# The steady-state loops of a fused two-layer graph-attention kernel: written out pass by pass, or one body with a hardware loop

## The chip, the cores and the metric

The kernel runs on one core of a Trainium2 chip (trn2). Its time is the device time in microseconds (us) of one execution. The core has five engines with an instruction stream each: PE (TensorE, matmuls; its weight loads are shown as PEld), DVE (VectorE), ACT (ScalarE), POOL (GpSimd) and SP (SyncE, which here only issues DMAs). Each stream is read by a sequencer of the engine. The streams meet only at semaphores.

## The reference

Sixteen graphs of 512 nodes with 256 features pass through two masked attention layers of one head (called L0 and L1 below, "L" slots in the code) and then through one masked attention layer of eight heads ("H" slots), each with a residual and a layer norm. Cut to what matters:

```python
# x: (16, 512, 256), adj: (16, 512, 512) of 0 and 1
for k in range(2):                                    # slots ("L", k, graph)
    q, kk = x @ Wq[k].T + bq[k], x @ Wk[k].T + bk[k]  # 128 wide
    scores = where(adj == 0, -1e10, q @ kk.T / sqrt(128))
    ctx = (softmax(scores) with masked places 0) @ x @ Wc[k].T
    x = layer_norm(x + ctx) * ln_g[k] + ln_b[k]
q, k, v = x @ Wq + bq, x @ Wk + bk, x @ Wv + bv       # 8 heads of 32, slots ("H", 0..7, graph)
scores = where(adj == 0, -inf, q @ k.T / sqrt(32)) per head
y = concat(softmax(scores) @ v) @ Wo + bo + x
out = layer_norm(y) * gamma + beta
```

## The kernel before

A **slot** is one attention matrix of 512 x 512: layer 0 or 1 of a graph, or one head of its third layer. A slot has four **tiles** of 128 rows. A graph has ten slots, so a pass over one graph has 40 tiles, and the kernel has 640.

A tile goes through the engines like this: PE computes its scores into a PSUM bank (`ps_s`, L762 or L768); DVE adds the mask and finds the row minimum of the negated scores (L1017, writes `masked_s` and `nm_l`/`nm_h`); ACT takes the exponential (L928, writes `probs` and the row sums); PE transposes it (L789, four transposes into `ps_t`); ACT or DVE copies it out (L934, L1024), and for an L slot DVE also writes the low part (L1052). PE computes scores four tiles ahead of the tile that it transposes, DVE masks three ahead, ACT exponentiates two ahead.

Between tiles PE does **jobs**: the products that feed and use the attention matrices (`QK`, `XW`, `AV` of the L slots, `QH`, `V`, `OG`, `WO` of the H slots), with their parts on ACT and DVE. The tables `PRO_BLOCKS`, `LOOP_JOBS` and `TAIL_JOBS` say behind which tile each half of a job runs and in which of three PSUM banks (`ps_j`). A `block` object turns a table into lists; `occupy` notes which job last held each bank, and PE's `bank` waits until that job's result was read.

Each engine has a `walk` that goes through a block tile by tile, and `program(walk)` calls it for four prologue blocks, then for the steady state with index `i`, then for the tail block. In the steady state one pass `i` does slots H3 to H7 of graph `i`, H0 to H2 of graph `i+1` and both L slots of graph `i+2`; there are 14 passes (`LOOPS`). SP and POOL have loops of their own over `range(LOOPS - 1)`, 13 passes each. `before_loop_body(i)` gives what is in the banks when pass `i` begins: for pass 0 that which the prologue left there, later that of pass `i-1`.

Every wait in a pass is for a semaphore value that grows with `i`, for example `NT * q + r + 1` with `q = 7 + 10 * i`. As `i` is a Python integer, all these values are constants in the instructions, and so are the DRAM addresses of the three loads of SP (L449, L465) and of POOL's store (L690). One pass of the code has 194 calls of `wait_ge` on PE, 171 on DVE, 134 on ACT, 39 on SP and 21 on POOL. Counted as different values of one semaphore formula they are at least 106 on PE, 75 on DVE, 53 on ACT, 17 on SP and 10 on POOL. `early(b, n)` is true only for Python integers below `n`; `settle` (L331) puts a semaphore instruction behind a wait.

The functions that the change touches, and what they are called from:

Of the kernel before, what the change touches and what calls it, by code (L numbers as in the profile page):

```python
# [22 lines left out]
LOOPS = NB - 2  # L23
# [7 lines left out]
LOOP_JOBS = [  # L31
    ("AV", (1, 2), "i+1", 1, (0, 0, 1, 1)),
    ("N", None, "i+1", 1, (4,)),
    ("M", None, "i+2", 0, (0,)),
    ("OG", (1, 0), "i", 0, (3, 5, 7)),
    ("R", None, "i", 0, (3,)),
    ("M", None, "i+2", 1, (5,)),
    ("QK", (0, 2), "i+2", 0, (2, 4)),
    ("XW", (2, 0), "i+2", 0, (8, 10)),
# [64 lines left out]
def graph_attention(nc, x, adj, l0, l1, out):  # L104
# [8 lines left out]
    with ctx:  # L113
# [148 lines left out]
        def slots_before(i):  # L262

            return sum(len(slots) for _, slots, _, _ in PRO_BLOCKS) + len(LOOP_SLOTS) * i
# [62 lines left out]
        def early(count, n):  # L327

            return isinstance(count, int) and count < n
# [4 lines left out]
            eng.sem_inc(waits_passed, 1)  # L334


        def program(walk):

            q, last = 0, {}
            for n, (ahead, slots, pre, jobs) in enumerate(PRO_BLOCKS):  # L340
                after = ("H", 3, 0) if n == len(PRO_BLOCKS) - 1 else None
                b_ = block(q, slots, pre=pre, jobs=jobs, last=last, after=after, at=q * NT - PRO_TILES, ahead=ahead,
                           prev=PRO_BLOCKS[n - 1][1][-1] if n else None)
                walk(b_)
                q += len(slots)
                last = b_.in_bank
            from_prologue = last

            def named(rows, i):
                graph_of = {"i": i, "i+1": i + 1, "i+2": i + 2}  # L350
                return [tuple(graph_of.get(v, v) if isinstance(v, str) else v for v in row) for row in rows]

            def before_loop_body(i):

                if i == 0:
                    return from_prologue
                return {bank: occupants for bank, occupants in block(0, (), jobs=named(LOOP_JOBS, i - 1)).in_bank.items()}

            for i in range(LOOPS):
                walk(block(slots_before(i), named(LOOP_SLOTS, i), jobs=named(LOOP_JOBS, i),  # L360
                           last=before_loop_body(i), before=True, after=("H", 3, i + 1), prev=("L", 1, i + 1)))
            i = LOOPS
            walk(block(slots_before(i), named(TAIL_SLOTS, i), jobs=named(TAIL_JOBS, i),
                       last=before_loop_body(i), before=True, prev=("L", 1, i + 1)))
# [78 lines left out]
        def _(sp):  # L443
            def load_adj(b, h):

                if not early(b, 2):
                    sp.wait_ge(mask0_ready, 2 * b + h)
                    settle(sp)
                sp.dma_start(adj_tile(b, h), adj_v[b][:, 2 * h:2 * h + 2]).then_inc(adj_loaded(b, h)[0], 16)  # L449
# [123 lines left out]
            turn_x2(0)  # L573
            stack_parts(0, 0, 0)
            stack_parts(1, 0, 0)
            for i in range(LOOPS - 1):
                q0 = slots_before(i)
                load_adj(i + 2, 0)
                turn_x(i + 2, 0)
                load_adj(i + 2, 1)  # L580
                turn_x2(i + 1)
                stack_parts(0, i + 1, (q0 + 1) * NT)
                load_x(i + 3)
                copy_maskh(i + 1, (q0 + 5) * NT, 1)
                turn_x(i + 2, 1)
                copy_mask1(i + 2)
                stack_parts(1, i + 1, (q0 + 6) * NT)
            i, q0 = LOOPS - 1, slots_before(LOOPS - 1)
# [22 lines left out]
        def _(pool):  # L611
# [96 lines left out]
            pool.tensor_tensor(x1[:], y_f[:], shift[:, 0:1, :].to_broadcast([P, NT, D]), ALU.add)\  # L708
                .then_inc(ln_done["L"], 1)
            layer_norm_l0(0, 1, x2)  # L710
            for i in range(LOOPS - 1):
                residual(i)
                layer_norm_l0(i + 1, 1, x2)
                layer_norm_l0(i + 2, 0, x1)
                split_x(i + 3)
                finish(i)
# [12 lines left out]
        def _(pe):  # L729
# [183 lines left out]
            pe.sem_inc(done["RB"], FIRST)  # L913
            pe.wait_ge(ident_in, 1)
            pe.wait_ge(mean_in, 1)
            program(walk)


        @blk.scalar
        def _(act):  # L920
            def exp(q, r, kind, n, b, pos):
                tile = NT * q + r
                act.wait_ge(masked, tile + 1)
                if not early(tile, 4):
                    act.wait_ge(transposed, tile - 3)
                nm, total = (nm_l, sum_l) if kind == "L" else (nm_h, sum_h)
                n = l_buffer(b, n) if kind == "L" else n
                act.activation(probs[:, r], masked_s[:, r], ACT.Exp, bias=nm[:, n, r:r + 1], scale=-1.0,  # L928
                               accum_out=total[:, n, r:r + 1]).then_inc(exps, 1)

            def copy_tile(q, r, kind, n, b, pos):
                act.wait_ge(transposed, NT * q + r + 1)
                dst = (pt_l[:, 0] if kind == "L" else pt_h[:, n % 4])[:, :, r * P:(r + 1) * P]
                act.activation(dst, ps_t[r % 2][:], ACT.Copy).then_inc(copied_act, 1)  # L934

            def job(name, banks, b, l, half, before, blk_):
                L = nth(b, l)
                if name == "S":

                    act.wait_ge(weights0_in, 16 * N_WEIGHTS0_IN)  # L940
                    for full, part in split_weights[0]:
                        act.activation(part(0), full, ACT.Copy, scale=UP).then_inc(weights_hi, 1)
                    act.wait_ge(bias0_ready, 1)
                if name == "W":

                    act.wait_ge(scaled, l)
                    for full, part in split_weights[l]:
                        act.activation(part(0), full, ACT.Copy, scale=UP).then_inc(weights_hi, 1)
                    act.wait_ge(bias_ready, 1)
                if name == "R":  # L950
                    act.wait_ge(r_h_ready, 2 * b + l + 1)
                    act.wait_ge(done["RB"], FIRST + 2 * b + l)
                    act.activation(r_wide.rearrange("p t h d -> p h t d"),
                                   r_h[:].unsqueeze(3).to_broadcast([P, 4, NT, HD]), ACT.Copy)\
                        .then_inc(r_wide_ready, 1)
                if banks is None or name == "B":
                    return
                bank = ps_j[banks[half % 2]][:]
                if name == "QK":
                    act.wait_ge(done["QK"], 2 * L + half + 1)  # L960
                    dst, bias = q_and_k(b, l)[half], (bq0, bk0)[half]
                    act.activation(dst[:, 0], bank, ACT.Identity, bias=bias[:, l:l + 1]).then_inc(qk_hi, 1)
                if name == "XW":
                    act.wait_ge(done["XW"], 2 * L + half + 1)
                    act.activation(xw[:, 0, 2 * half:2 * half + 2].rearrange("p t e -> p (t e)"), bank, ACT.Copy,  # L965
                                   scale=1 / UP)\
                        .then_inc(xw_hi, 1)
                if name == "QH":
                    act.wait_ge(done["QK"[half]], DC * b + l + 1)
                    if not early(b, 1):  # L970
                        act.wait_ge(bounced[half][l], 16 * b)
                    bias = (bq1, bk1)[half]
                    act.activation(parts[:, l, 2 * half], bank, ACT.Identity, bias=bias[:, l:l + 1])\  # L973
                        .then_inc(hi_ready["QK"[half]], 1)
                if name == "OG" and half == 2:
                    g = l
                    act.wait_ge(done["RB"], FIRST + 2 * b + g + 1)
                    act.wait_ge(ot_ready, FIRST + 2 * b + g)
                    act.activation(rb[:], ps_j[banks[1]][:], ACT.Copy).then_inc(rb_ready, 1)

            def walk(b_):
                for j in b_.pre:
                    job(*j, b_)
                for k in range(b_.n):
                    for t in b_.tiles_at(k, b_.ahead - 2):
                        exp(*t)
                    copy_now(b_, k)
                    for j in b_.late_jobs(k):
                        job(*j, b_)

            def copy_now(b_, k):
                t = b_.tile(k)
                if not by_dve(*t[:2]):
                    copy_tile(*t)

            act.sem_inc(rb_ready, FIRST)
            program(walk)


        @blk.vector  # L1000
        def _(dve):
# [199 lines left out]

            dve.sem_inc(y_ready["F"], FIRST)
            dve.sem_inc(ot_ready, FIRST)
            program(walk)

            dve.wait_ge(weights_in, 16 * N_WEIGHTS_IN)
            dve.wait_ge(moments_ready["F"], NB)
# [57 lines left out]
```

## Time and profile before

| | |
|---|---|
| time, median of 3 runs | 1264.48 us (1263.8 to 1266.4) |
| the profiled execution | 1263.8 us, its span 1262.1 us |
| instructions in the span | 28364 |
| PE busy | 93% of the span |
| DVE busy | 83% |
| ACT busy | 70% |
| POOL busy | 39% |
| granted TensorE clock, mean | 0.994 of full |

"Busy" counts what the engine itself executes. Semaphore, register and branch instructions and DMA issues are the sequencer's; they are listed with a q behind the engine (DVEq, SPq) and are not in the busy time. In a timeline row the bracket gives the idle time of the engine just before it and what ended it. "issue" is a time in which the engine waited for nothing that the profile shows. The span is the time from the first to the last instruction; the time of an execution has a little more around it.

### The profile page before, as it was taken

To read this page: it belongs to the slowest core of one execution; us is meant where nothing else is said; L and a number is where in the kernel's file an instruction comes from. 1 tells how busy PE (TensorE), PEld (TensorE's weight loads), DVE (VectorE), ACT (ScalarE), POOL (GpSimd) and SP (SyncE) were. 2 spreads that over 40 slices of the span, in tenths; PEclk is the share of its full clock that TensorE was granted. 3 is DMA by queue.
4 is the path that set the end of the run, shared out by engine and by line. 5 is a ranking of instruction groups with operands and counts; after the bars stand their busy time and mean duration, and the time that the engine had idled before them with its cause. 6 is when DMAs were issued, how large, how long until landed. Compare 5 with 4: busy or idle time off the path is not lost.

```text
span 1262.1 us, 28364 instructions
## 1 busy us (share of the span) xinstructions
PE 1168.8 (93%) x9440; PEld 843.7 (67%) x9440; DVE 1046.9 (83%) x2771; ACT 879.6 (70%) x2018; POOL 491.5 (39%) x338
## 2 busy tenths in 40 slices
PE   4876999999999999999999999999999999999896
PEld 2643667677676767767676776767677676776564
DVE  3776888979798897979889797988979888897786
ACT  3235786777778677786767778676777867677674
POOL 2342233443363344336333433633344354334420
PEclk9999999999999999999999999999999999999999
DMA  8115263353625234271523527254342724333321
GB/s 251 50 34 137 48 159 76 103 117 92 160 51 163 73 101 118 83 169 51 153 84 100 118 71 182 52 136 100 97 122 69 183 52 138 97 81 89 84 69 34
DMA packets 182208, 130.84 MB, mean 104 GB/s; under 512 B 108464, under 2 KB 161712, under 8 KB 182064
## 3 DMA queue, kind: packets, MB, share of 16 engines
q1 hardware_dynamic: 179904, 121.16, 37.3%
q0 software_dynamic: 2160, 7.87, 1.8%
q8 instruction: 78, 1.28, 0.4%
q14 instruction: 66, 0.54, 0.1%
HBM read 61.87 MB, written 25.17 MB: 69 GB/s over the span
## 4 chain that ended last, share of the span: by engine, by line
PE 52%; DVE 23%; issue 11%; ACT 10%; DMA 2%; SPq 1%; POOL 1%; DVEq 0%; ACTq 0%; POOLq 0%
PE ps_j L776 17%; PE ps_t L789 13%; PE ps_j L877 9%; DVE masked_s L1017 8%; PE ps_s L768 5%; ACT probs L928 4%; PE ps_j L894 4%; PE ps_s L762 3%; DVE y_l L1161 2%; ACT pt_h L934 2%; DVE pt_l L1052 2%; DVE parts L1169 2%; DVE stats_L L1037 2%; ACT parts L973 1%; ACT xw L965 1%
## 5 line engine op out<-in xcount | busy, mean ns | idle before, releaser
L928 ACT ACTIVATE probs<-masked_s,nm_h 128x512 f32<-128x512 f32 x512 | 367.7, 718 | 137.6 <-DVE nm_h L1017 136.5
L789 PE MATMUL ps_t<-ident,probs 128*128 128x128 f32 x2560 | 390.6, 275 | 37.7 <-ACT pt_h L934 20.1
L789 PEld LDWEIGHTS ps_t<-ident,probs 128*128 128x128 f32 x2560 | 301.6, 141 | 132.7 <-ACT probs L928 63.6
L1017 DVE CUSTOM_DVE_ANT_0 masked_s<-ps_s,mask_h 128x512 f32<-128x512 f32 x512 | 341.9, 681 | 54.8 <-PE ps_s L768 54.6
L934 ACT ACTIVATE pt_h<-ps_t 128x512 f32<-128x512 f32 x376 | 221.9, 590 | 93.6 <-PE ps_t L789 90.2
L768 PE MATMUL ps_s<-stack 128*128 128x512 f16 x512 | 194.0, 380 | 9.2 <-DVE nm_h L1017 6.5
L776 PE MATMUL ps_j<-xw,pt_l 128*128 128x256 f16 x1536 | 186.3, 276 | 3.6 <-DVE pt_l L1052 3.6
L776 PEld LDWEIGHTS ps_j<-xw,pt_l 128*128 128x128 f16 x1536 | 151.9, 99 | 32.4 <-DVE pt_l L1052 3.9
L622 POOL TENSOR_TENSOR rstd_L<-var_eps_L,minus_half 128x4 f32<-128x4 f32 x32 | 32.8, 1024 | 301.3 <-DVE var_eps_L L1047 301.3
L877 PE MATMUL ps_j<-pt_h,v 128*32 128x256 f32 x2048 | 123.6, 382 | 1.7 <-DVE pt_h L1024 1.7
L622 POOL TENSOR_TENSOR rstd_F<-var_eps_F,minus_half 128x4 f32<-128x4 f32 x16 | 16.3, 1018 | 275.5 <-DVE var_eps_F L1047 275.5
L776 PE MATMUL ps_j<-xt,wq 128*128 128x512 f16 x384 | 95.7, 386 | 20.1 <-DMA xt<-xs 13.6
L1024 DVE COPY pt_h<-ps_t 128x512 f32<-128x512 f32 x136 | 93.3, 686 | 19.0 <-PE ps_t L789 18.7
L1052 DVE TENSOR_TENSOR pt_l<-ps_t,pt_l 128x512 f16<-128x512 f32 x128 | 88.3, 690 | 19.5 <-ACT pt_l L934 13.4
L928 ACT ACTIVATE probs<-masked_s,nm_l 128x512 f32<-128x512 f32 x128 | 92.1, 720 | 16.2 <-DVE nm_l L1017 16.2
L776 PE MATMUL ps_j<-wc,xt 128*128 128x256 f16 x768 | 97.8, 273 | 5.0 <-DVE qt L1136 5.0
L934 ACT ACTIVATE pt_l<-ps_t 128x512 f16<-128x512 f32 x96 | 56.7, 591 | 62.8 <-PE ps_t L789 62.7
L762 PE MATMUL ps_s<-kt,qt 128*128 128x512 f16 x372 | 99.6, 379 | 0.2
L928 ACT ACTIVATION_READ_ACCUMULATOR probs<-masked_s,nm_h 128x1 f32 x512 | 97.8, 191 | 0.0
L877 PEld LDWEIGHTS ps_j<-pt_h,v 128*32 128x32 f32 x2048 | 60.3, 109 | 53.2 <-issue 19.3
L776 PE MATMUL ps_j<-xt,wk 128*128 128x512 f16 x384 | 94.0, 381 | 0.0
L776 PEld LDWEIGHTS ps_j<-wc,xt 128*128 128x128 f16 x768 | 74.9, 98 | 25.7 <-issue 5.8
(107 smaller groups left out, 1718.9 us busy)
## 6 DMA issues: line engine op xcount, KB each, us to landing
stack<-bounce SPq DMA_DIRECT2D x256, 128.0 KB, 3.2
bounce<-parts SPq DMA_DIRECT2D x64, 256.0 KB, 3.1
adj_t<-adj_dram SPq DMA_DIRECT2D x29, 512.0 KB, 4.7
x<-x_dram SPq DMA_DIRECT2D x16, 512.0 KB, 4.0
mask_a<-mask_a SPq DMA_DIRECT2D x16, 512.0 KB, 4.0
mask_h<-mask_a SPq DMA_DIRECT2D x64, 128.0 KB, 3.3
out_dram<-y_f POOLq DMA_DIRECT2D x15, 512.0 KB, 3.4
stack<-adj_dram SPq DMA_DIRECT2D x2, 512.0 KB, 5.8
```

Source lines behind the costliest of these rows:

```text
L622: pool.tensor_tensor(rstd[s][:], var_eps[s][:], minus_half[:], ALU.pow).then_inc(rstd_ready[s], 1)
L762: last = pe.matmul(dst, q_t[:, a, r * P:(r + 1) * P], k_t[:, c], start=n_ == 0, stop=n_ == 2)
L768: pe.matmul(dst, stack[:, n, 0, r * P:(r + 1) * P], stack[:, n, 1, :], start=True, stop=True).then_inc(scores_done, 1)
L776: last = pe.matmul(dst, lhs(a, e), rhs(c, e), start=n == 0, stop=n == len(terms) - 1 and not more)
L789: last = pe.transpose(ps_t[r % 2][:, t], probs[:, r, t * P:(t + 1) * P], ident[:])
L877: last = pe.matmul(out_bank[h * HD:(h + 1) * HD, 2 * r * P:2 * (r + 1) * P], v1[:, t, col:col + HD], pt_h[:, h, t, 2 * r * P:2 * (r + 1) * P],
L894: last = pe.matmul(out_bank[:, t * D:(t + 1) * D], ot[:, g, at:at + P], wo1[:, g], start=g == 0, stop=g == 1)
L928: act.activation(probs[:, r], masked_s[:, r], ACT.Exp, bias=nm[:, n, r:r + 1], scale=-1.0, accum_out=total[:, n, r:r + 1]).then_inc(exps, 1)
L934: act.activation(dst, ps_t[r % 2][:], ACT.Copy).then_inc(copied_act, 1)
L1017: dve.tensor_tensor_reduce(out=masked_s[:, r], in0=ps_s[scores_bank(pos)][:], in1=m[:, r], scale=-scale, scalar=NONE_LEFT, op0=ALU.add, op ...
L1024: dve.tensor_copy(dst, ps_t[r % 2][:]).then_inc(copied_dve, 1)
L1052: dve.tensor_tensor(dst, full, high, ALU.subtract).then_inc(ready, 1)
```

## The change

Five Python loops become hardware loops (`Fori`), one on each engine: the instructions of one pass are in the program once, the sequencer keeps `i` in a register and branches back at the end of the body. `i` is then a symbolic value, so the waited-for values and the DRAM addresses that depend on it are computed by register instructions of the sequencer. The prologue and the tail stay written out. As pass 0 and the later passes now share one body, `before_loop_body` returns the occupants left by the prologue and those of the pass before together, and PE waits for both.

```diff
-        def program(walk):
+        def program(walk, loop):
...
             def before_loop_body(i):
 
-                if i == 0:
-                    return from_prologue
-                return {bank: occupants for bank, occupants in block(0, (), jobs=named(LOOP_JOBS, i - 1)).in_bank.items()}
-
-            for i in range(LOOPS):
+                return {bank: from_prologue.get(bank, ()) + occupants
+                        for bank, occupants in block(0, (), jobs=named(LOOP_JOBS, i - 1)).in_bank.items()}
+
+            with loop(0, LOOPS) as i:
                 walk(block(slots_before(i), named(LOOP_SLOTS, i), jobs=named(LOOP_JOBS, i),
                            last=before_loop_body(i), before=True, after=("H", 3, i + 1), prev=("L", 1, i + 1)))
...
-            for i in range(LOOPS - 1):                 # SP
+            with sp.Fori(0, LOOPS - 1) as i:
...
-            for i in range(LOOPS - 1):                 # POOL
+            with pool.Fori(0, LOOPS - 1) as i:
...
-            program(walk)                              # PE, ACT, DVE
+            program(walk, pe.Fori)                     # act.Fori, dve.Fori on the others
```

## Rows read from the trace of the kernel before

**Rows 1.** The page: span, instructions, busy time of each engine.

```profile
span 1262.1 us, 28364 instructions
PE 1168.8 (93%) x9440; PEld 843.7 (67%) x9440; DVE 1046.9 (83%) x2771; ACT 879.6 (70%) x2018; POOL 491.5 (39%) x338
```

**Rows 2.** Stretches: length; PE, PEld, DVE, ACT, POOL busy; clock, DMA share, GB/s.

```profile
0.00:131.00 131.00, 88.33 (x552) 57.67 (x552) 81.59 (x206) 49.89 (x109) 39.17 (x31) 0.96 0.43 117
131.00:1167.00 1036.00, 1005.56 (x8233) 734.37 (x8232) 896.01 (x2376) 770.02 (x1767) 427.72 (x289) 1.00 0.41 106
...
495.00:569.00 74.00, 71.91 (x592) 52.57 (x590) 64.22 (x172) 54.97 (x126) 31.12 (x21) 1.00 0.43 108
```

**Rows 3.** Timeline of PE: the idle places, in several passes.

```profile
175.38 0.63 PE L789 MATMUL ps_t<-ident,probs 128*128 128x128 f32 x4 [1.03 <-ACT pt_h L934]
...
249.26 0.41 PE L789 MATMUL ps_t<-ident,probs 128*128 128x128 f32 x2 [1.03 <-ACT pt_h L934]
...
501.37 0.30 PE L789 MATMUL ps_t<-ident,probs 128*128 128x128 f32 x1 [0.67 <-ACT probs L928]
...
543.92 0.39 PE L768 MATMUL ps_s<-stack 128*128 128x512 f16 x1 [0.40 <-DVE nm_h L1017]
...
1137.00 0.63 PE L789 MATMUL ps_t<-ident,probs 128*128 128x128 f32 x4 [1.03 <-ACT pt_h L934]
```

**Rows 4.** Busy time in stretches of 5 us of the pass that begins at 501.

```profile
525.00:530.00 5.00, 5.00 (x32) 3.09 (x31) 4.67 (x13) 4.65 (x12) 0.00 (x0) 1.00 0.01 3
530.00:535.00 5.00, 5.00 (x45) 4.30 (x44) 4.89 (x10) 3.69 (x9) 0.00 (x0) 1.00 0.40 138
...
540.00:545.00 5.00, 3.91 (x23) 2.18 (x21) 4.91 (x17) 3.61 (x8) 2.42 (x3) 1.00 0.58 184
...
550.00:555.00 5.00, 5.00 (x46) 3.50 (x39) 2.57 (x6) 3.94 (x11) 4.67 (x3) 1.00 0.76 256
```

**Rows 5.** Timeline of DVE in that pass, ahead of PE's longest idle place.

```profile
535.05 0.17 DVE L1147 TENSOR_SCALAR some_l<-sum_l 128x4 f32<-128x4 f32 x1
535.25 0.18 DVE L1149 RECIPROCAL r_l<-some_l 128x4 f32<-128x4 f32 x1
535.46 0.88 DVE L1161 SCALAR_TENSOR_TENSOR y_l<-ps_j,r_l,x 128x256 f32<-128x256 f32 x2
...
540.05 0.38 DVE L1043 BATCH_NORM_AGGREGATE moments_L<-stats_L 128x2 f32<-128x6 f32 x4
540.47 0.17 DVE L1046 TENSOR_SCALAR minus_mean_L<-moments_L 128x4 f32<-128x4 f32 x1
```

**Rows 6.** Instructions of sequencers, by line: count, duration ns min/median/max.

```profile
L334 DVEq EVENT_SEMAPHORE  x720: 21/50/50, 9.8 to 1255.5; - x180
...
L787 PEldq EVENT_SEMAPHORE  x638: 51/51/1177, 32.1 to 1243.7; - x160
...
L1225 POOLq MOVE  x1: 39/39/39, 0.1 to 0.1; - x1
...
L113 SPq COMPARE_BRANCH  x1: 41/41/41, 1261.7 to 1261.7; - x1
```

**Rows 7.** PE's sequencer in a stretch of 0.9 us, and the weight load it prepares.

```profile
L787 PEldq EVENT_SEMAPHORE  x1: 51/51/51, 404.9 to 404.9; - x1
...
405.92 0.14 PEld L789 LDWEIGHTS ps_t<-ident,probs 128*128 128x128 f32 x1
```

**Rows 8.** DMA queues (packets, MB, share of 16 engines), and a small load.

```profile
q8 instruction: 78, 1.28, 0.4%
q14 instruction: 66, 0.54, 0.1%
...
shift_c<-l_b_columns SPq DMA_DIRECT2D x1, 2.0 KB, 1.7
```

**Rows 9.** Longest waits of SP's and POOL's streams: total us, times, longest.

```profile
SPq L334 <- POOL ys L637: 277.8, 32, 33.0
...
POOL rstd_L L622 <- DVE var_eps_L L1047: 301.3, 32, 37.6
```

More of the change, by code:

```diff
@@ L996, in _ @@
             act.sem_inc(rb_ready, FIRST)
-            program(walk)
+            program(walk, act.Fori)
         @blk.vector
@@ L1203, in _ @@
             dve.sem_inc(ot_ready, FIRST)
-            program(walk)
+            program(walk, dve.Fori)
             dve.wait_ge(weights_in, 16 * N_WEIGHTS_IN)
```

## The prediction, made before the change was run

> **What bounds the kernel now.** I first read the page's first lines for the span and the share of each engine [rows 1], then the busy time by stretch [rows 2]. The reader is to see there that 1036 of 1262 us are steady state, that PE is busy in 1005.6 of them, and that a pass of 74 us holds 71.9 us of PE and 64.2 us of DVE. Then I looked in PE's timeline for its idle places [rows 3]. There are three in a pass, the same in each pass: 0.67 us at the pass's first transposes, 0.40 us before a scores tile and 1.03 us before the next transposes, 2.1 us together, which is 74 less 71.9. The long one recurs at 175.38 and, 13 passes later, at 1137.00: a period of 961.62 / 13 = 73.97 us. So PE sets the pace, and whatever is not behind PE's own work must fall into these 2.1 us to be free.
>
> The third view, by 5 us, says what makes the long idle place [rows 4]: from 525 to 545 the rows have DVE busy 4.67, 4.89 and 4.91 us of 5, and PE falls to 3.91 in the last of these; by 550 to 555 DVE has fallen to 2.57. For some 24 us ahead of that place (525 to 548) DVE is the engine that is behind; the masks of the tiles come late because of it. In this stretch 1 us more on DVE is about 1 us more of idle PE. Elsewhere DVE has room.
>
> **The change part by part.** The arithmetic, the tiles and their order are untouched. What changes is what the sequencers read.
>
> 1. Removed: fetching each pass's code again. The page has 1.28 + 0.54 MB of instruction packets for 28364 instructions [rows 1, 8], 64 bytes each. PE's 78 packets of 16 KB take 0.4% of 16 engines' span, about 1.0 us each. They lie beside other work: nothing in [rows 3] but the three regular idle places stops PE. What the fetches might cost is in the spread of the period: passes take 73.97 us on average, and the one from 175.38 to 249.26 took 73.88 [rows 3], about as short as they come, so at most some 0.1 us a pass, 1.4 us in all. I take 0 and keep -1.4 for the range.
>
> 2. Added: register instructions. A pass of the code has 194 waits on PE, 171 on DVE, 134 on ACT. If each value is computed once, 106, 75 and 53 instructions are added; if once per wait, 194, 171 and 134. The trace of before has nearly none; the nearest rows are a MOVE of 39 ns on POOL, the 51 ns of a semaphore instruction on PE and the 50 ns on DVE [rows 6]. I take 50 ns.
>  - On PE that is 5.3 to 9.7 us of sequencer time in a pass. It costs nothing while the sequencer is ahead. At 404.9 it passes the semaphore instruction for transposes whose weights are loaded at 405.92 [rows 7]: 1.0 us ahead, room for 20 of them, and no tile has more than some six. Cover gone, all of it would be on the path: 14 x 5.3 to 9.7 = 74 to 136 us. What I do charge is at the three idle places, where the sequencer stands at a wait: it can compute the second value of that instruction only after the first wait has passed, because the wait is attached to what comes next. One of 51 ns at each place: 0.15 us a pass.
>  - On DVE most of it is behind 0.7 us masks. It shows where DVE waits for its own last result with short operations: after the reciprocal (ends 535.43) the line L1161 starts at 535.46, with three waits of other engines in between in the code, and again around L1043 and L1046 [rows 5]. There the values behind a wait come one after the other. I count eight such instructions in the saturated stretch: 8 x 50 ns = 0.4 us. Bounds: 0 if they are computed ahead, and all of the roughly 57 waits in these 24 us, 2.9 us.
>  - On ACT, busy 55 of 74 us [rows 2], nothing. If its cover goes, it delays the exponential by 0.05 to 0.1 us a tile, late for the transposes.
>
> 3. Added: 13 back edges on each engine, an addition and a branch: 39 + 41 ns by [rows 6], 0.08 us. PE's lies just ahead of the first transposes of the pass, where PE waits 0.67 us anyhow [rows 3], so 0; uncovered, 13 x 0.08 = 1 us. The Trainium skill ("Advanced Engine Details and Errata", Control Flow Timing) has about 108 ns for a compare-and-branch, where the SP row has 41; by that an uncovered back edge would be 1.9 us in all instead of 1.0.
>
> 4. Added: PE waits for the prologue's bank occupants in every pass, at most a handful of semaphore instructions of 51 ns [rows 6] whose values are long reached. They stand in front of the first jobs, behind PE work of 0.3 us and more; 0, and 14 x 0.3 = 4 us without that cover.
>
> 5. Moved: the addresses of three SP loads and POOL's store come from registers, and SP's 39 waits too. Behind SP's waits are all its transposes, mask copies and stack transfers; but SP spends 277.8 us waiting for POOL's `ys` alone and POOL 301.3 us waiting for DVE [rows 9]. Some 40 x 40 ns = 1.6 us a pass, spread over that: 0. If one chain were tight, `stack` would be late for the scores of H0 or H4.
>
> The sum: 0.15 + 0.40 = 0.55 us a pass, times 14 = 7.7 us. Against the profiled execution's own 1263.8 us (span 1262.1 [rows 1] and 1.7 around it) that is 1271.5 us, 0.6% slower. The median of the runs is 0.7 us above the profiled one, so the median should be about 1272.
>
> **Rivals.**
>
> A. *Everything is hidden.* The terms above shrink to nothing: the values are computed while the sequencer waits, and what DVE loses is taken from its small pauses. For it: PE 1.0 us ahead [rows 7]. Against: 24 saturated us of DVE in each pass. Time 1262 to 1266.5.
>
> B. *The back edge finds its code gone.* The body of a pass is 592 + 590 engine instructions on PE [rows 2], about 75 semaphore instructions (L787 has 40 of them, [rows 6]) and 106 to 194 register instructions, at 64 bytes 87 to 93 KB; on DVE 172 + about 73 + 75 to 171, 20 to 27 KB; on ACT, likewise, 15 to 20 KB. If the sequencer must load the head of the body again at each back edge, it stands for a small load's latency, 1.7 us [rows 8], up to 1.7 + 1.0 with the 16 KB packet. PE covers 0.67 of it in its idle place, so 1.0 to 2.0 us are lost at 13 back edges: 13 to 27 us on top of the 7.7. DVE and ACT stall too, but behind the first transposes PE has 5 us of `AV` jobs and these take it up. Time 1285 to 1299. Its sign in the profile would be as many instruction packets as now. The trace before doesn't decide: its code never goes back.
> The Trainium skill says of this that a taken branch whose target isn't in the current two-page window forces a fetch before execution can go on ("Runtime: NRT & Kernel Launch", Instruction fetch mechanics). That speaks against this change. By its figure of 32 KB, 128 KB on TensorE ("Advanced Engine Details and Errata", ISA Cache), all the bodies would fit. By the first the time is rival B's, by the second the forecast's; no run of before shows which.
>
> C. *DVE's sequencer becomes the bound in the saturated stretch.* If the waits ride on register instructions, DVE's sequencer can't run ahead there and all 57 instructions are exposed: 2.9 us a pass, 1263.8 + 40 = 1304. It decides from the point where the sequencer's share of a mask exceeds its 0.7 us. Two or three of 50 ns a mask are far from it.
>
> D. *Faster.* The mechanism would be the code packets: 78 of about 1 us, each on one DMA engine in front of data packets. If they hold up `xt` or `stack` loads in passes where PE has no slack, the loop gives the time back. The price from the period's spread is 1.4 us, 1262.4; it passes the 0.2% only if the fetches also make part of the regular 2.1 us, which recur alike wherever the packets fall. Down to 1259.
>
> **How the numbers follow.** A change within 0.2% (2.5 us) is about what a measurement of this kernel can't tell from none. Forecast, partly exposed, 1266.5 to 1282: 0.42. A: 0.20. B: 0.22. C and other large losses, over 1299: 0.08. D by over 0.2%: 0.08. Slower 0.42 + 0.22 + 0.08 = 0.72, same 0.20, faster 0.08. The range leaves out C and a part of D: from 1262 to 1299. The forecast's own range is 1266.5 to 1282.
>
> **What would show it.** The forecast: period of about 74.5 us; the idle place before L789 that was 1.03 grows to about 1.4 to 1.5, the one at the pass's start from 0.67 to about 0.72; PE's and DVE's busy time unchanged; gaps of 0.1 to 0.2 us more around L1149, L1161 and L1046; instruction packets down to those of prologue, one pass and tail, a fifth of the bytes. A: period 73.9 to 74.1. B: packets as before, and a stop of over 1 us on PE at each pass's start. C: gaps before every DVE mask between 525 and 548 of the pass that I read. D: a period under 73.9 with idle places gone. I would be wrong in kind if register instructions take well over 50 ns, or if idle time appears on PE in places that had none, since then PE's sequencer isn't 1 us ahead where a tile has many waits.

## The result and the profile after

The changed kernel takes 1309.31 us (median; 1306.81 to 1309.4), the kernel before 1264.14 us beside it on the same chip (1261.96 to 1266.4): a ratio of 1.0347 with an interval of 1.0331 to 1.0362. It is 45 us slower where 8 were forecast, and lies above the range. All lines of the kernel after are one lower than before (L1016 is the mask that was L1017).

The page of the kernel after, its first lines, its instruction queues (packets, MB, share of 16 engines) and its chain:

```profile
span 1307.8 us, 31920 instructions
...
PE 1184.3 (91%) x9440; PEld 842.8 (64%) x9440; DVE 1047.7 (80%) x2771; ACT 875.3 (67%) x2018; POOL 495.6 (38%) x338
...
q14 instruction: 81, 0.66, 0.2%
q8 instruction: 15, 0.25, 0.1%
...
PE 32%; DVE 28%; issue 21%; ACT 13%; DVEq 2%; DMA 2%; POOL 1%; SPq 1%; ACTq 0%; POOLq 0%
```

DVE and ACT do what they did in [rows 1], within 5 us; PE's 15 us more are no more matmuls (x9440 in both). Of the 42 us by which the 14 passes are longer (see below), 30.5 are idle time of PE and 11.5 count as busy, although the times of the single matmuls there add up to the same in both kernels (2623 and 2626 us): they overlap less. q8, PE's queue, went from 78 packets to 15. q14, that of the other engines, *rose* from 66 to 81, although each of them has its pass only once in the program now. The two queues answer the question of rival B differently: PE's body of 1327 instructions stays where it is, another engine's does not. Together they carry 0.91 MB where before they carried 1.82, half of it and not the fifth that was forecast; with the stop gone it is 0.37 MB, a fifth (e4). A fifth of the chain is "issue", time in which an engine waits for nothing that the profile shows.

The same views by stretch: what lies ahead of the passes, the steady state, and one pass of 77 us (to be held against the three rows of [rows 2]):

```profile
0.00:131.00 131.00, 88.98 (x533) 58.34 (x534) 78.36 (x197) 45.96 (x99) 38.61 (x31) 0.93 0.44 117
131.00:1210.00 1079.00, 1017.83 (x8235) 731.06 (x8236) 897.25 (x2379) 767.33 (x1772) 429.27 (x286) 1.00 0.38 101
...
518.00:595.00 77.00, 72.64 (x588) 52.17 (x588) 63.90 (x171) 54.43 (x127) 31.49 (x22) 1.00 0.38 103
```

The steady state is 1079 us long instead of 1036. From the first transposes of each pass to those of the next, pass 0 takes 74.39 us and the 13 later ones 77.0 to 77.9. The body is the same; what the later ones have and pass 0 doesn't is a back edge ahead of them. The 14 passes sum to 1077.85 us, before to 1035.87: 42 of the 45.7 us between the spans. The other 3.7 lie ahead of the first pass, where every looped kernel below was 1.2 to 5.4 us longer than before in its profile. Most of that need not belong to the loops. The profile of before has the highest granted clock of all in its first 131 us, 0.96 [rows 2]; after has 0.93 there and the others 0.91 to 0.95. And the kernel before itself varies as much: its runs beside the experiments take 1262.1 to 1272.5 us, those under 1262.9 with a mean clock of 0.991 and those over 1270.5 with 0.986. How much of the 3.7 us is due to the loops stays open.

The loop's line in the kernel after, all its instructions of sequencers (count, duration min/median/max, first and last start):

```profile
L358 DVEq FUSED_REGOPS  x14: 85/85/85, 134.8 to 1140.1; - x14
...
L358 PEldq COMPARE_BRANCH  x14: 83/215/239, 208.0 to 1211.5; - x14
...
L358 ACTq COMPARE_BRANCH  x14: 40/45/45, 209.0 to 1212.5; - x14
...
L358 DVEq COMPARE_BRANCH  x14: 60/68/68, 211.4 to 1214.9; - x14
```

A branch itself is short. What comes behind it is the matter. DVE's timeline around its branch at 519.83, and ACT's:

```profile
518.93 0.69 DVE L1023 CAST pt_l<-ps_t 128x512 f16<-128x512 f32 x1
519.73 0.69 DVE L1051 TENSOR_TENSOR pt_l<-ps_t,pt_l 128x512 f16<-128x512 f32 x1
523.16 0.69 DVE L1016 CUSTOM_DVE_ANT_0 masked_s<-ps_s,mask_h 128x512 f32<-128x512 f32 x1 [2.74 <-issue]
523.78 0.08 DVE L1016 DVE_READ_ACCUMULATOR2_ANT nm_h<- 128x1 f32 x1
```

```profile
519.85 0.58 ACT L933 ACTIVATE pt_h<-ps_t 128x512 f32<-128x512 f32 x1
523.89 0.72 ACT L927 ACTIVATE probs<-masked_s,nm_h 128x512 f32<-128x512 f32 x1 [3.46 <-DVE nm_h L1016]
```

DVE's sequencer issues nothing for 3.01 us after the start of the branch (2.78 to 3.02 over the 13 back edges). A packet of q14 starts 1.0 us after the branch (up to 1.24 at others) and takes 0.3 to 0.6 us; what passes in the 1.3 us or more between its end and the next instruction, the trace doesn't show. The mask is late, and ACT stands 3.46 us for it. The other engines' sequencers go on 0.04 us (PE), 0.24 (ACT), 0.22 (POOL) and 0.17 us (SP) after their branches.

And PE, its idle places in this pass, all of them, to be held against the three of [rows 3]:

```profile
517.96 0.65 PE L788 MATMUL ps_t<-ident,probs 128*128 128x128 f32 x4 [0.73 <-DVE pt_l L1051]
...
531.96 0.63 PE L788 MATMUL ps_t<-ident,probs 128*128 128x128 f32 x4 [0.68 <-DVE pt_h L1023]
...
536.99 0.66 PE L788 MATMUL ps_t<-ident,probs 128*128 128x128 f32 x4 [0.43 <-ACT pt_h L933]
...
540.73 0.63 PE L788 MATMUL ps_t<-ident,probs 128*128 128x128 f32 x4 [1.13 <-DVE pt_h L1023]
...
561.95 0.63 PE L788 MATMUL ps_t<-ident,probs 128*128 128x128 f32 x4 [0.18 <-DVE pt_h L1023]
563.76 0.39 PE L767 MATMUL ps_s<-stack 128*128 128x512 f16 x1 [0.44 <-DVE nm_h L1016]
565.09 0.66 PE L788 MATMUL ps_t<-ident,probs 128*128 128x128 f32 x4 [0.94 <-ACT pt_h L933]
```

PE does not stop at the pass's head. It goes on for 13 us on what is ahead of it, and then three places appear that were not there before: 0.68, 0.43 and 1.13 us, at tiles 5, 8 and 9 of the pass, where it waits for DVE and ACT. How a stop of 3 us turns into idle time that ends 12 to 21 us later is in the rows of 5 us (columns as in [rows 2]):

```profile
518.00:523.00 5.00, 5.00 (x44) 4.35 (x45) 2.31 (x5) 1.44 (x5) 3.89 (x3) 1.00 0.01 2
523.00:528.00 5.00, 5.00 (x48) 3.48 (x50) 4.73 (x15) 2.71 (x7) 1.60 (x1) 1.00 0.31 107
528.00:533.00 5.00, 4.32 (x48) 2.19 (x44) 4.31 (x17) 2.46 (x6) 1.03 (x1) 1.00 0.34 107
...
538.00:543.00 5.00, 3.87 (x29) 2.71 (x28) 4.28 (x8) 2.97 (x9) 4.92 (x3) 1.00 0.55 105
```

PE is full in the first two, on work that DVE had prepared. DVE, 2.31 of 5 in the first, is then busy 4.73: it tries to catch up, and PE has eaten the lead before it has. How little room DVE has there can be read in the trace of before, at the head of the pass that begins at 501:

```profile
500.00:505.00 5.00, 4.33 (x38) 3.58 (x37) 4.82 (x11) 3.06 (x7) 4.62 (x3) 1.00 0.01 3
505.00:510.00 5.00, 5.00 (x40) 3.82 (x39) 4.74 (x15) 2.91 (x8) 1.74 (x2) 1.00 0.38 135
510.00:515.00 5.00, 5.00 (x54) 2.90 (x52) 4.71 (x18) 3.31 (x7) 1.03 (x1) 1.00 0.21 78
```

DVE is busy 14.27 of these 15 us. It has 0.7 us of room, and the stop takes 3.

### The profile page after: what moved, and what is told of

Read it like the earlier page. It is cut to its first block, busy times and chain, and to the rows that moved or that the text cites. A ratio compares the mean times of both kernels' runs of the same rounds, so it can differ in the third digit from the quotient of the medians.

```text
span 1307.8 us, 31920 instructions
## 1 busy us (share of the span) xinstructions
PE 1184.3 (91%) x9440; PEld 842.8 (64%) x9440; DVE 1047.7 (80%) x2771; ACT 875.3 (67%) x2018; POOL 495.6 (38%) x338
## 4 chain that ended last, share of the span: by engine, by line
PE 32%; DVE 28%; issue 21%; ACT 13%; DVEq 2%; DMA 2%; POOL 1%; SPq 1%; ACTq 0%; POOLq 0%
DVE masked_s L1016 11%; PE ps_j L775 8%; PE ps_t L788 8%; ACT probs L927 6%; PE ps_j L876 5%; PE ps_j L893 4%; DVE y_l L1160 3%; ACT pt_h L933 3%; PE ps_s L761 3%; PE ps_s L767 3%; DVE stats_L L1036 2%; DVE pt_l L1051 2%; ACT parts L972 1%; DVE pt_l L1023 1%; ACT xw L964 1%
## 5 line engine op out<-in xcount | busy, mean ns | idle before, releaser
L788 PE MATMUL ps_t<-ident,probs 128*128 128x128 f32 x2560 | 395.0, 277 | 66.7 <-DVE pt_h L1023 28.6
L1016 DVE CUSTOM_DVE_ANT_0 masked_s<-ps_s,mask_h 128x512 f32<-128x512 f32 x512 | 341.0, 680 | 90.3 <-PE ps_s L767 65.2
L1023 DVE COPY pt_h<-ps_t 128x512 f32<-128x512 f32 x136 | 93.3, 686 | 18.4 <-PE ps_t L788 18.2
```

The costliest lines, as they stand in the source:

```text
L788: last = pe.transpose(ps_t[r % 2][:, t], probs[:, r, t * P:(t + 1) * P], ident[:])
L1016: dve.tensor_tensor_reduce(out=masked_s[:, r], in0=ps_s[scores_bank(pos)][:], in1=m[:, r], scale=-scale, scalar=NONE_LEFT, op0=ALU.add, op ...
L1023: dve.tensor_copy(dst, ps_t[r % 2][:]).then_inc(copied_dve, 1)
```

## The experiments

The theory: **DVE, and DVE alone, stands about 3 us at each of 13 back edges** because the head of its body has to be loaded again; its rival: the register instructions and their waits cost the time, and the stop is only where they show. The second question was the rest. In all kernels below the loop is made by a small generator, `trips(fori)`, so that `range` can stand in its place:

```diff
-            with loop(0, LOOPS) as i:
+            for i in loop(0, LOOPS):
...
+def trips(fori):
+    def loop(start, end):
+        with fori(start, end) as i:
+            yield i
+    return loop
```

Their lines are seven above those of after (L1023 is the mask). The results together; "period" is that of the median steady pass, "14 passes" is their sum less the 1035.87 us of before, "q14" the code packets of the engines other than PE. Each ratio is to runs of the kernel before on the same chip beside it, whose medians were 1264.14 us for after, 1267.22 for e1 to e4, 1266.66 for e5 to e9 and 1265.71 for e10 to e12; so the ratios can be compared down the table, the times only within such a group:

| kernel | time, us | ratio to before | period, us | 14 passes | q14 |
|---|---|---|---|---|---|
| before | 1264.14 | 1 | 73.89 (mean 73.97) | 0 | 66 |
| after | 1309.31 | 1.0347 [1.0331, 1.0362] | 77.1 | +42.0 | 81 |
| e1_dve_out | 1270.91 | 1.0039 [1.0021, 1.0057] | 74.23 | +4.4 | 39 |
| e2_dve_only | 1308.52 | 1.0316 [1.0277, 1.0356] | 76.8 to 77.9 | +42.6 | 107 |
| e3_head0 | 1272.93 | 1.0040 [1.0024, 1.0057] | 74.29 | +4.2 | 17 |
| e4_hint | 1271.29 | 1.0036 [1.0017, 1.0055] | 74.28 | +3.9 | 15 |
| e5_pairs | 1291.33 | 1.0203 [1.0173, 1.0233] | 74.29 and 77.1 | +21.8 | 59 |
| e6_head48 | 1271.49 | 1.0049 [1.0032, 1.0065] | 74.28 | +3.9 | 16 |
| e7_head64 | 1302.23 | 1.0291 [1.0264, 1.0319] | 76.6 | +35.3 | 82 |
| e9_hint_swap | 1270.85 | 1.0036 [1.0021, 1.0052] | 74.12 | +1.6 | 15 |
| e10_act_out | 1271.68 | 1.0048 [1.0029, 1.0067] | 74.14 | +1.8 | 32 |
| e11_pe_out | 1270.97 | 1.0053 [1.0035, 1.0071] | 74.22 | +3.1 | 15 |
| e12_pe_only | 1267.95 | 1.0025 [1.0011, 1.0038] | 73.95 | +0.8 | 66 |

**e1_dve_out**: DVE's passes written out, the other four engines looped.

```diff
-            program(walk, trips(dve.Fori))
+            program(walk, range)
```

> The changed kernel with DVE's 14 passes written out again; PE, ACT, SP and POOL keep their loops. Theory T (DVE's sequencer stands about 3 us at each of its 13 back edges, because the code at the head of its body is no longer there; 13 x about 2.8 us = 37 us of the 45, the rest is register instructions): the stop of 2.7 us on DVE goes, the period falls from 77.1 to 74.0 to 74.4, time 1265 to 1271. Rival R (the register instructions of all engines cost the 3.1 us a pass): only DVE's part goes, 1285 to 1300. Rival P (PE's sequencer no longer runs ahead): 1300 to 1309, nothing gained.

The period falls to 74.23, and of after's 42 us 4.4 are left. Hence the four other loops together, with their registers, cost 4.4 us.

**e2_dve_only**: the other way round, only DVE looped (`range` on PE and ACT, Python loops on SP and POOL; PE's added waits for the prologue's occupants stay in, here and in e12).

> The mirror image: only DVE has the loop, the other four engines are written out. T: 1301 to 1307, all but the other engines' registers. R: about a third of the 45 us, 1275 to 1285. P: 1264 to 1268.

All of it is back: +42.6 us, stops of 2.79 to 3.04 us after DVE's branch, PE's idle places at tiles 5, 8 and 9. The time, 1308.5, is a little over the 1307 that I had set as the most. q14 has 107 packets, 41 more than before. e1 and e2 leave no doubt about the engine, but they don't separate the stop from DVE's register instructions; both are there in e2 and both gone in e1.

**e3_head0** and **e4_hint** keep all loops and all register instructions and change only how DVE's loop lies, or branches:

```diff
-            program(walk, trips(dve.Fori))
+            program(walk, trips(lambda a, b: nc.Fori(a, b, engines=..., head_slot={dve.engine: 0})))    # e3
+            program(walk, trips(lambda a, b: nc.Fori(a, b, engines=..., hint_back_edge=True)))          # e4
```

`head_slot` pads in front of the loop so that its head falls on that slot of a block of 128 instructions (a slot is here the place of one instruction, not one of the attention slots). `hint_back_edge` puts a prefetch hint for the branch target into the body.

> The changed kernel with the head of DVE's loop body put at the first slot of an instruction fetch block; nothing else. The body has 327 instructions; the changed kernel fetches five packets of 128 instructions on DVE in a pass, at positions that say that the body straddles four blocks. T in its form 'the body straddles one block too many': with the head at a block's start it straddles three, nothing is fetched in the steady state and the time is that without the stop, 1265 to 1272. T in its form 'any back edge of this body fetches': 1305 to 1311. R and P: 1305 to 1311.

> The changed kernel with a branch prefetch hint at the top of each pass on DVE, head where it was. T: the head's block is fetched ahead of the branch, the stop shrinks from 3 us to under 0.5 us, 1265 to 1275; the packets on the queue stay as many. R and P: 1305 to 1311, 13 instructions more make no difference.

Both take the stop away: the next DVE instruction comes 0.28 and 0.26 us after the branch, and the periods are 74.29 and 74.28. e3's time, 1272.93, is 0.9 us over the range that I had given. The rival falls here, as the register instructions are the same and only 4 us remain. The place in e4, DVE's timeline around its branch (at 431.9), and its queues:

```profile
430.96 0.69 DVE L1030 CAST pt_l<-ps_t 128x512 f16<-128x512 f32 x1
431.76 0.69 DVE L1058 TENSOR_TENSOR pt_l<-ps_t,pt_l 128x512 f16<-128x512 f32 x1
432.53 0.69 DVE L1023 CUSTOM_DVE_ANT_0 masked_s<-ps_s,mask_h 128x512 f32<-128x512 f32 x1
```

```profile
q8 instruction: 15, 0.25, 0.1%
q14 instruction: 15, 0.12, 0.0%
```

The two operations that were 3.43 us apart are 0.77 us apart. One expectation missed: with the hint I had thought that the packets would stay and only come earlier; they are gone. So something of the body was being thrown out that the hint keeps in. I read it so, without a run that shows it directly: the hint takes the place of loading the block that follows in the program.

**e5_pairs**: DVE's body holds two passes, in 7 trips; the back edges are halved.

```diff
+def pairs(start, end):
+    with dve.Fori(start, end, 2) as i:
+        yield i
+        yield i + 1
```

> The changed kernel with two passes in the body of DVE's loop: 7 trips, 6 back edges instead of 13, a body of some 650 instructions. T: each back edge stops DVE as before (about 3 us; the body is longer than four blocks of 128), so passes alternate between 74.3 us and 77.1 us, and the time is about 1270 + 6 x 2.8 = 1287 (range 1283 to 1292). If the cost went with the code that is fetched in a pass instead of with the back edge: no change, 1305 to 1311.

The passes alternate, 74.29 without and 77.0 to 78.0 with a back edge ahead; the stop is 2.79 to 3.07 us. Less the 3.9 us that are left without any stop (e4), 17.9 us for 6 back edges is 3.0 each, as after's 38.1 for 13 is 2.9. The cost is one of each back edge.

**e6_head48** and **e7_head64** are one pair: the same body, its head put on slot 48 or slot 64. Why there: packets on q14 are 8 KB, which at 64 bytes is 128 instructions. In after, DVE's code is fetched five times a pass: at the head, and when its sequencer is about at instructions 10, 46, 166 and 298 of 327. DVE's 327 instructions from slot 48 end at slot 375, inside three blocks (384); from slot 64 they end at 391, in a fourth.

> The head of DVE's body at slot 48 of a block. 48 + 327 = 375 slots, three blocks of 128. T in the form 'one block too many': no stop, 1265 to 1273, as with slot 0. If slot 0 helped because a branch to a block's start is cheap: a stop of 1 to 3 us, 1285 to 1311.

> The head at slot 64: 64 + 327 = 391 slots, four blocks of 128, otherwise the same program as with slot 48. T in the form 'one block too many': the stop of 3 us at each back edge is back, 1305 to 1311, with five packets on DVE a pass. If the alignment as such was what helped: 1265 to 1275.

Sixteen slots of padding decide some 31 us. In e7 the five fetches of a pass come at the head and at about instructions 7, 60, 199 and 322; the fourth block begins at instruction 320 (64 + 320 = 384), so the last fetch comes about when the body enters it, 5 instructions ahead of the branch. Four blocks touched and five fetched leave one that is outside the body. e6 never enters a fourth block, and no code packet comes in its passes 2 to 13. The loop's line and DVE's timeline at the back edge of e7 (branch at 517.3), and its queue, against the same line and queue of e6. The first of the fifteen branches is the jump over the padding; its target has not been fetched either, and DVE stands 2.98 us behind it in e7, 2.83 in e6 and 2.94 in e3, once:

```profile
L106 DVEq COMPARE_BRANCH  x15: 58/68/74, 134.0 to 1207.4; - x15
```

```profile
517.18 0.69 DVE L1058 TENSOR_TENSOR pt_l<-ps_t,pt_l 128x512 f16<-128x512 f32 x1
520.46 0.69 DVE L1023 CUSTOM_DVE_ANT_0 masked_s<-ps_s,mask_h 128x512 f32<-128x512 f32 x1 [2.58 <-PE ps_s L774]
```

```profile
q14 instruction: 82, 0.67, 0.2%
```

```profile
L106 DVEq COMPARE_BRANCH  x15: 50/56/74, 133.3 to 1175.3; - x15
```

```profile
q14 instruction: 16, 0.13, 0.0%
```

The stop is back in e7 (2.78 to 3.09 us), and the trace puts part of it down to PE's `ps_s`. That is a label only: a mask is three tiles ahead of the transposes and its scores four, so this one's scores were there before PE's transposes of 515.41, 5 us earlier. The time, 1302, is under the 1305 that I had expected: at tile 5 PE loses 0.33 us instead of 0.75. Less the 3.9 us that are left without a stop, a back edge costs 2.4 us here and 2.9 in after; why the same stop costs less here stays open.

What is then left in e4 is 0.38 us a pass, measured by comparing, tile by tile, the median time between transposes: +0.36 at tile 21, +0.07 at tile 24, -0.03 at tile 23, nothing elsewhere. In e4 it looks like this, and has to be held against [rows 3]:

```profile
429.99 0.65 PE L795 MATMUL ps_t<-ident,probs 128*128 128x128 f32 x4 [0.64 <-DVE pt_l L1058]
...
471.17 0.63 PE L795 MATMUL ps_t<-ident,probs 128*128 128x128 f32 x4 [0.17 <-DVE pt_h L1030]
...
472.98 0.39 PE L774 MATMUL ps_s<-stack 128*128 128x512 f16 x1 [0.43 <-DVE nm_h L1023]
...
474.30 0.66 PE L795 MATMUL ps_t<-ident,probs 128*128 128x128 f32 x4 [0.94 <-ACT pt_h L940]
```

**e9_hint_swap** is e4 with ACT's two waits ahead of the exponential in the other order. The second wait's value is computed after the first wait has passed; ACT began the exponential 0.11 us after the mask's end instead of 0.03.

```diff
-                act.wait_ge(masked, tile + 1)
                 act.wait_ge(transposed, ...)
+                act.wait_ge(masked, tile + 1)
```

> The hint of the earlier run, and ACT's exponential waits for the transposes of four tiles ago first and for the mask second. In the looped kernels ACT's sequencer passes the wait for the mask on the register instruction of the second wait, and the exponential starts 0.11 us after the mask's end instead of 0.03. Theory S (this 0.08 us on each exponential behind DVE's stretch makes the remaining 0.38 us a pass, 5 us in all): the lag returns to 0.03 and the time to 1264 to 1269, period 73.9 to 74.1. Rival (DVE's or PE's own register instructions make it): period stays 74.28, 1268 to 1273.

The lag returns to 0.03 and the period goes from 74.28 to 74.12: 0.16 of the 0.38 us, less than half. Theory S in its full form misses, by the time (1264 to 1269 expected, 1270.85 measured) and just by the period. By the ratio to before e9 and e4 can't be told apart (both 1.0036); the gain is in the trace alone.

**e10_act_out, e11_pe_out, e12_pe_only**: e4 with ACT, or PE, written out, and PE alone looped.

```diff
-            program(walk, trips(act.Fori))       # e10; pe.Fori in e11
+            program(walk, range)
```

> What is left once DVE's stop is gone is +0.38 us a pass over the kernel before (ratio 1.004), nearly all of it at tile 21 of the pass (+0.36). This kernel has the back-edge hint on DVE, and ACT's passes written out; PE and DVE still read registers. The wait order in the exponential gave back 0.16 of the 0.38. Theory R1 (ACT's register instructions are about half of the rest): tile 21 at +0.15 to +0.20, +0.2 us a pass, time ratio 1.001 to 1.003. Rival R2 (DVE's and PE's registers are nearly all, as the term of the sum had it): +0.35 us a pass, ratio 1.004.

> Hint on DVE, PE's passes written out; ACT and DVE read registers. R1 with PE as the other half: +0.15 to +0.20 us a pass at tile 21, ratio 1.001 to 1.003. If PE's sequencer has no part (its 1 us of lead covers it): +0.38 us a pass, ratio 1.004. Instruction packets return to about the kernel before's on PE's queue (78), and if those packets cost nothing the time shows only the registers.

> Only PE is looped; ACT, DVE, SP and POOL are written out. PE's 1327 instructions a pass with 118 register instructions. The forecast charged 50 ns at each of three idle places, 0.15 us a pass: period 74.1, ratio 1.0015. If PE's registers are hidden: period 73.9 to 74.0, ratio 1.000. If they are the whole rest: 74.3, ratio 1.004.

Against before, tile by tile: e10 +0.24 us a pass (+0.21 at tile 21), e11 +0.32 (+0.36 at tile 21, -0.08 at tile 0), e12 +0.06 (0 at tile 21, +0.07 at tile 0). e2, where DVE alone has registers, has +0.21 at tile 21. So ACT's registers make about 0.15 of the 0.38 and PE's 0.06 or 0.07. DVE's share can't be stated as one number, as the engines wait for one another: alone (e2) its registers cost 0.21 at tile 21, but taken away last (e1) they give back only 0.11 there, and the period only falls from 74.28 to 74.23. Against the expectations: e10's passes are near R1 (0.2), e11's nearer "no part", e12's are as if PE's registers were hidden; all three ratios, 1.0048, 1.0053 and 1.0025, lie above what was expected and above what 0.8 to 3.1 us in the passes make (1.0006 to 1.0025). The stretch ahead of the passes, 1.2 to 3.3 us longer in these three profiles, is of the size of that difference, and before itself varies by more there.

**What the loops gave back.** 14 times 0.38 is 5.3 us, but the 14 passes of e4 together are only 3.9 longer. The rest is a gain. In before eight passes take 73.87 to 73.89 us and six take 74.00 to 74.26; the six are 1.5 us over the others in all. The same six are longer in e12 and five of them in e1, where DVE is written out too. In e4, e6, e9, e10 and e11, where DVE's loop fetches nothing, all passes but the first and the last are alike within 0.06 us. In before DVE begins an operation 0.3 to 0.4 us later at six places than in the other passes, and at five of the six a code packet of q14 begins 0.6 to 1.3 us later; e6 and e11 have no such place. One of them, and the same place a pass later:

```profile
458.78 0.69 DVE L1024 CAST pt_l<-ps_t 128x512 f16<-128x512 f32 x1
459.95 0.69 DVE L1052 TENSOR_TENSOR pt_l<-ps_t,pt_l 128x512 f16<-128x512 f32 x1 [0.48 <-DVE pt_l L1024]
...
533.04 0.68 DVE L1024 CAST pt_l<-ps_t 128x512 f16<-128x512 f32 x1
533.83 0.69 DVE L1052 TENSOR_TENSOR pt_l<-ps_t,pt_l 128x512 f16<-128x512 f32 x1
```

So written-out code has a price on DVE as well, some 1.5 us in 14 passes. That it goes with DVE's written-out passes is shown by these kernels; that it is the fetch itself is inferred from the packets.

No kernel with loops was faster than the one before.

## Why the prediction was wrong

**The forecast's mechanism for the register instructions held, at about its size.** Without the stop the loops cost 3.9 us in the passes and 1.0036 in time, where the sum had 7.7 us: 0.38 us a pass where 0.55 was forecast, less the 1.5 us that are gained.
- The fetches that are gone, which the sum took at nothing with -1.4 us kept for the range: -1.5 us. The spread of the period in [rows 3] had the right size, but it comes from DVE's code, not from PE's packets.
- PE's term, 0.15 us at three idle places: 0.07, and at the pass's first transposes alone, where its back edge lies too (e12).
- DVE's term, 0.40 in the saturated stretch: 0.21 where DVE alone has registers, 0.11 or less beside the others', and at the place named, ahead of the transposes that wait for DVE in that stretch. I said that the place of 1.03 us would grow to 1.4 or 1.5; instead it is 0.94 and a new one of 0.17 stands 3 us ahead of it, with the 0.40 grown to 0.43.
- ACT at nothing: 0.15. The bound that I named (0.05 to 0.1 us a tile, "late for the transposes") is what happened: 0.08 us on the exponential.
- Register instructions at 50 ns: medians of 32 to 57 in the trace (`ALU_OP` 32 on PE, 35 on ACT, 40 on DVE, fused ones 42, 46 and 57). A pass has about 118 on PE, 84 on ACT and 99 on DVE, between the two counts given for each. They also took over waits: PE's semaphore instructions fell from 1155 to 596.
- SP, POOL and the added occupants at nothing: e1, which has all of them, is longer only at tiles 0, 21 and 24, where e4 or e12 is too.

**The step that failed is the back edge, and it decided the time.** The sum has it in part 3 as an addition and a branch of 0.08 us, counted as 0 on PE and not looked at on DVE; on DVE it cost 2.9 us each time, 38 of the 42 us. The case that happened is in rival B, and there the step that failed is: "DVE and ACT stall too, but behind the first transposes PE has 5 us of `AV` jobs and these take it up." The mechanism was described rightly, with too low a price and on the wrong engine:
- *On which engine.* I looked at PE's body because it is the largest. It is the one that isn't loaded again (q8 15 packets, 0.04 us after the branch). The Trainium skill gives TensorE 128 KB and the other engines 32 KB ("Advanced Engine Details and Errata", ISA Cache); PE's 1327 instructions are 85 KB, and the trace agrees with the page. By 64 bytes DVE's 327 are 20.9 KB and would also fit. The runs show why that sum doesn't settle it: 24 KB of blocks (e6) stay, 32 KB of blocks (e7) do not. What counts is how many blocks of 8 KB the body touches, and with four of them one too many is loaded for the head to stay; that it is the block behind the body that displaces it, I infer from e4 and from the fifth fetch in e7. The sentence of the Trainium skill that a taken branch whose target isn't in the window of two pages forces a fetch ("Runtime: NRT & Kernel Launch", Instruction fetch mechanics) describes DVE's stop as the trace has it, a fetch behind the branch and no instruction until it is there. For PE its window of two pages of 16 KB doesn't hold: 85 KB are branched back over without a fetch.
- *At what price.* I had 1.7 to 2.7 us from the small loads [rows 8] and measured 2.8 to 3.1 us. Of that 1.0 to 1.3 us pass before the packet starts.
- *Whether PE's cover holds.* I compared the stop with the 5 us of jobs right behind it and found it covered. It is covered there. But the lead is used up by it, and the question is whether DVE can rebuild it before PE needs it. After the stop DVE is 4.73 us of 5 busy, and PE then pays 0.75 + 0.65 + 1.31 = 2.7 us at tiles 5, 8 and 9: nearly the full 3.0 us come through. I took only the stretch from 525 to 548 of my pass as one in which DVE is behind, and wrote "Elsewhere DVE has room". That was wrong, and the trace of before could have shown it: from 500 to 515, around and behind the place where DVE's back edge now lies, DVE is busy 14.27 of 15 us.

With the measured price in it, B's sum closes: 13 back edges by the 2.8 us between the periods of after and e4 is 36.4, with the 3.9 us that are left without a stop 40.3, and the passes measured 42.0 more (two of them, of 77.6 and 77.9 us, were longer than 77.2).

**The other rivals.** A, all hidden: closest for PE's loop alone (e12), not for the whole. C's time of 1304 was the nearest, but its mechanism is not there: DVE's gap stands at one mask in a pass, not before every mask from 525 to 548. Its sign and B's are told apart by just that. D, faster: code packets gone on PE's queue gave nothing back; e11, which has 78 of them again, and e4, which has 15, have periods of 74.22 and 74.28. The 1.5 us that were given back, about D's price of 1.4, are DVE's, and smaller than what the registers cost.

**The chances.** 0.22 for B was given to a question that the trace of before couldn't answer, whether the code is still there; what it costs if not could be read there. The range reached to what B costs if DVE's stop is covered. Had B's price been worked out for each engine, uncovered too, the range would have had to reach to 13 x 3, that is 1310.

## What to carry to other kernels

When a written-out loop becomes a hardware loop, compute for each engine how many blocks of its code the body touches, not only its size, and look at the code packets of each queue in the profile after: packets that don't fall name the queue, and the engine whose sequencer stands behind its branch is the one. Here a prefetch hint on the back edge, or padding ahead of the loop that puts its head on another slot, took 38 of the 42 us away.
A stall on an engine that feeds the bottleneck is free only if it can be caught up: ask not what the bottleneck has to do right behind it, but how much room the stalled engine has until the bottleneck runs out of prepared work.
When two waits ride ahead of one operation and their values come from registers, put the one that passes last at the end, so that nothing is left to compute behind it.

## What the runs showed of the hardware

- DVE's sequencer stood 2.8 to 3.1 us when a branch target had to be fetched; with the target there, 0.26 to 0.32 us.
- Code came in packets of 128 instructions (8 KB) on q14 and of 16 KB on PE's queue. On DVE a body in three blocks stayed (e3, e6), one in four did not (after, e7), but did with the hint (e4).
- PE's `COMPARE_BRANCH` took 215 ns (83 to 239), the others' 45 to 68 (medians). With PE alone looped the passes were 0.07 us longer where the back edge lies, and no more in all (e12).
- Written-out code cost DVE 0.3 to 0.4 us at a few places in the 14 passes, 1.5 us of PE's time together; a loop whose body stays has none of it.
- A hardware loop removed semaphore instructions, because register instructions carry waits themselves; with the hint, 3570 more instructions in the span cost 5.3 us in the passes, less the 1.5 us gained.
